# A feed-forward expert computed in two parts by batch element, in a gated cross-attention and mixture-of-experts layer

**Trace summary.** The page is one execution under the profiler, slowest core; times in us unless marked ns, Lnnn a source line. Parts: engine busy times, 40 slices in busy tenths (PEclk is TensorE's granted clock), DMA queues, the critical chain, the costliest instruction groups (busy, mean ns, idle before and its releaser), DMA issues.

```text
span 280.0 us, 5400 instructions; the slowest of 8 cores (278.4 to 280.0 us)
## 1 busy us (share of the span) xinstructions
PE 270.2 (96%) x1993; PEld 184.8 (66%) x1993; DVE 210.8 (75%) x569; ACT 186.5 (67%) x370; POOL 119.6 (43%) x131
## 2 busy tenths in 40 slices
PE   8989989999999999999999999999999899999994
PEld 3477956656766756766666666675455599888882
DVE  6479999998888977988888899997010154746996
ACT  1357306655776756876677566686899758988880
POOL 7395759424912930770680456150240142001540
PEclk9999999999999999999999999999999979999999
DMA  5446929912007005104402500300320000054001
GB/s 124 114 113 137 166 72 188 143 30 85 4 0 212 5 0 160 57 2 102 118 0 52 165 2 1 87 0 0 88 77 0 2 0 0 4 130 172 1 2 37
DMA packets 8837, 18.56 MB, mean 66 GB/s; under 512 B 1791, under 2 KB 4576, under 8 KB 8810
## 3 DMA queue, kind: packets, MB, share of 16 engines
q1 hardware_dynamic: 8810, 18.21, 26.7%
HBM read 11.07 MB, written 2.18 MB: 47 GB/s over the span
## 4 chain that ended last, share of the span: by engine, by line
PE 83%; DVE 10%; ACT 3%; issue 2%; POOL 0%; DVEq 0%; ACTq 0%; POOLq 0%
PE ps_s L523 20%; PE ps_y L604 16%; PE ps_a L571 11%; DVE max_x L1093 6%; PE ps_m L571 4%; PE ps_a L709 3%; PE ps_a L710 3%; PE ps_a L713 3%; PE ps_m L776 3%; PE ps_s L742 2%; PE ps_s L740 2%; PE ps_s L739 2%; PE ps_s L661 2%; PE ps_a L577 2%; ACT probs L924 1%
## 5 line engine op out<-in xcount | busy, mean ns | idle before, releaser
L1093 DVE TENSOR_REDUCE max_x<-ps_a 128x1 f32<-128x400 f32 (+1 forms) x189 | 98.8, 567 | 8.9 <-PE ps_a L571 8.3
L924 ACT ACTIVATE probs<-ps_s 128x512 f32<-128x512 f32 x154 | 80.5, 613 | 21.4 <-PE ps_s L523 21.0
L523 PE MATMUL ps_s<-q,kx 128*128 128x512 f32 x223 | 93.2, 429 | 0.0
L571 PE MATMUL ps_a<-kx,q 128*128 128x400 f32 (+1 forms) x189 | 68.1, 374 | 1.9 <-issue 1.2
L523 PEld LDWEIGHTS ps_s<-q,kx 128*128 128x128 f32 x223 | 41.2, 188 | 26.1 <-ACT probs L924 11.1
L1399 POOL TENSOR_SCALAR q<-q_rows,head_mask 128x512 fp32r<-128x512 f32 (+1 forms) x32 | 47.0, 1486 | 6.0 <-DMA q_rows<-q_parts 6.0
L924 ACT ACTIVATE k_parts<-ps_s 128x512 f32<-128x512 f32 x69 | 36.5, 615 | 9.2 <-PE ps_s L523 8.8
L1093 DVE TENSOR_REDUCE max_x<-ps_m 128x1 f32<-128x400 f32 (+1 forms) x67 | 38.0, 567 | 6.0 <-PE ps_m L571 6.0
L571 PEld LDWEIGHTS ps_a<-kx,q 128*128 128x128 f32 x189 | 35.7, 190 | 9.0 <-DVE max_x L1093 3.2
L604 PE MATMUL ps_y<-probs,v 128*9 128x256 f32 (+1 forms) x576 | 37.0, 380 | 0.1
L1410 POOL TENSOR_SCALAR_AFFINE_SELECT probs<-probs 128x512 f32<-128x512 f32 x11 | 7.0, 638 | 68.2 <-ACT probs L924 68.2
(11 more groups left out here) (210 smaller groups left out, 430.8 us busy)
## 6 DMA issues: line engine op xcount, KB each, us to landing
ctx_in<-in_ffn_w SPq DMA_DIRECT2D x8, 512.0 KB, 4.4
kx<-k_rows SPq DMA_DIRECT2D x12, 232.1 KB, 3.4
kx<-k_parts SPq DMA_DIRECT2D x9, 232.1 KB, 4.8
k_rows<-up_lo SPq DMA_DIRECT2D x3, 512.0 KB, 9.7
q_rows<-q_parts SPq DMA_DIRECT2D x21, 64.0 KB, 2.6
q<-gate_rows SPq DMA_DIRECT2D x2, 512.0 KB, 7.0
probs<-gate_rows SPq DMA_DIRECT2D x2, 512.0 KB, 8.6
q<-shift_t SPq DMA_DIRECT2D x8, 64.0 KB
```

What stands on the lines that cost most here:

```text
L523: pe.matmul(out, chunk, rows, start=True, stop=True).then_inc(scores_ready, 1)
L571: mm = pe.matmul(out[:, 0:width], q_n[:, i, CROSS, qt * P:(qt + 1) * P], kx[:, g, k0:k0 + width], start=True, stop=True)
L924: act.activation(out, score_banks[score_bank(number)].rearrange("p (i n) -> p i n", n=width), ACT.Exp, scale=SCALE).then_inc(exp_done, 1)
L1093: nc.vector.tensor_reduce(out, src, AX_X, ALU.max).then_inc(unit_reduced, 1)
```

**Old kernel.**

| | before |
|---|---|
| median of 3 runs | 281.7 us |
| lowest run | 281.41 us |
| the profiled execution, its time | 281.72 us |
| its span, slowest core (core 1) | 280.0 us, mean granted clock 0.992 |
| its span, core 3 | 279.5 us, mean granted clock 1.000 |
| TensorE matmuls busy | 270.2 us (96%) x1993 |
| VectorE, ScalarE, GpSimd busy | 210.8, 186.5, 119.6 us |
| chain that ended last | TensorE 83%, VectorE 10%, ScalarE 3% |

**Computes.**

```python
x = x + tanh(g_xattn) * xattn(layernorm(x), ctx)        # x: (16, 256, 128)
x = x + tanh(g_ffn) * ffn(layernorm(x))

def ffn(x):                                             # EMB 128, HID 512, E 8, TOPK 2
    logits = silu(x @ rw1 + rb1) @ rw2 + rb2            # the router, "expert 0" in the kernel
    k_logits, k_index = top_k(logits, 2)
    k_prob = softmax(k_logits)
    for e in range(8):                                  # experts 1 to 8 in the kernel
        we = sum(where(k_index == e, k_prob, 0))
        out += we[:, None] * (silu(x @ w1[e] + b1[e]) @ w2[e] + b2[e])
```

**Change tried.**

`HALVED` goes from 2 to 3, so expert 2 is computed on 256 columns for each element. Its first part (up, SiLU, rounded copy, remainder, down) stands between the first element's logits and the second element's first hidden blocks on TensorE; on ScalarE the four SiLUs stand ahead of the copy of the second element's rows, the four rounded copies behind it. Its second part stands where all of expert 2 stood. The SiLUs of the first part wait for the logits of the first element alone. The rest is numbering.

```diff
--- before.py
+++ after.py
@@ -78,7 +78,7 @@
     M, NE = HID // P, E + 1
 
 
-    HALVED = 2
+    HALVED = 3
 
 
 
@@ -105,7 +105,10 @@
         return b * HALVED * M + e * M + m if e < HALVED else B * HALVED * M + (e - HALVED) * M + m
 
     def parts_no(e, m, b):
-        return b * M + m if e == 1 else B * M + (e - HALVED) * M + m
+        return b * (HALVED - 1) * M + (e - 1) * M + m if e < HALVED else B * (HALVED - 1) * M + (e - HALVED) * M + m
+
+    def last_part(e):
+        return B - 1 if e < HALVED else 0
 
 
     UNITS = [("cross", qt, i, kc) for i in range(GROUP) for qt in range(2) for kc in range(QUARTERS)]
@@ -874,26 +877,30 @@
             up(1, 3)
             router_down(0, 0)
             router_down(0, 1)
+            for m in range(M):
+                up(2, m)
             down(1, 0)
             down(1, 1)
             turn_rows(1)
             down(1, 2)
             down(1, 3)
-            for e in range(HALVED):
+            for m in range(M):
+                down(2, m)
+            for e in range(2):
                 for m in range(M):
                     up(e, m, 1)
             for t in range(2):
                 router_down(1, t)
-            for e in range(HALVED, NE):
+            for e in range(2, NE):
                 for m in range(M):
                     if e < E:
-                        up(e, m)
+                        up(e, m, last_part(e))
                     elif m < M - 1:
                         for n in (0, 1) if m == 0 else (m + 1,):
                             up(e, n)
                     if e == 3 and m == 2:
                         transpose_gates()
-                    down(e - 1, m, B - 1 if e == HALVED else 0)
+                    down(e - 1, m, last_part(e - 1))
             for m in range(M):
                 down(E, m)
             turn_sum()
@@ -994,7 +1001,7 @@
                 n, rows = hidden_no(e, m, b), rows_of(e, b)
                 act.wait_ge(up_ready, n + 1)
                 if m == 0 and e == 2:
-                    act.wait_ge(logits_ps, B)
+                    act.wait_ge(logits_ps, b + 1)
                 elif m == 0 and e > 2:
                     act.wait_ge(down_ready, e - 2)
                 act.activation(hid[e % 2][:, m, rows], ps_h[:, (n + 1) % RING_H, 0:rows.stop - rows.start],
@@ -1061,16 +1068,20 @@
                 silu(1, m)
             for m in range(M):
                 hidden_hi(1, m)
+            for m in range(M):
+                silu(2, m)
             rows_hi(1)
-            for e in range(HALVED):
+            for m in range(M):
+                hidden_hi(2, m)
+            for e in range(2):
                 for m in range(M):
                     silu(e, m, 1)
                     if e == 1 and m > 0:
                         hidden_hi(1, m - 1, 1)
-            for e in range(HALVED, NE):
+            for e in range(2, NE):
                 for m in range(M):
-                    silu(e, m)
-                    hidden_hi(*((e, m - 1) if m > 0 else (e - 1, M - 1, B - 1 if e == HALVED else 0)))
+                    silu(e, m, last_part(e))
+                    hidden_hi(*((e, m - 1, last_part(e)) if m > 0 else (e - 1, M - 1, last_part(e - 1))))
                     if e == 2 and m == 0:
                         act.wait_ge(diff_done, 1)
                         act.activation(half_tanh, diff, ACT.Tanh, scale=0.5).then_inc(tanh_done, 1)
@@ -1319,13 +1330,15 @@
             rows_lo(1)
             dve.wait_ge(fb_in, DMA)
             dve.wait_ge(ffn_gate_set, 1)
+            for m in range(M):
+                hidden_lo(2, m)
             for m in range(M - 1):
                 hidden_lo(1, m, 1)
-            for e in range(HALVED, NE):
+            for e in range(2, NE):
                 if e == 2:
                     best_two()
                 for m in range(M):
-                    hidden_lo(*((e, m - 1) if m > 0 else (e - 1, M - 1, B - 1 if e == HALVED else 0)))
+                    hidden_lo(*((e, m - 1, last_part(e)) if m > 0 else (e - 1, M - 1, last_part(e - 1))))
                     if e == 2 and m == 0:
                         probabilities()
                     if e == 2 and m in (1, 2):
```

**Forecast.** The prediction took TensorE on core 1 at about 226 to 242 us as the limit. Work +0.1, gaps -0.4 and +0.2 gave -0.1 us, a possibly spared clock fall -0.2: 281.5 us, range 280.0 to 283.2 us.

**Effect.** The edit cost 0.69% of the run time.

The changed kernel takes 283.23 us (median of 6 runs) where the kernel before took 281.36 us beside it: 1.0069 times as long, with a 95% interval of 1.005 to 1.0088, so about 1.9 us slower. One run on each side (308.98 and 304.89 us) fell into a slower state, in which the cores of a die show a lower granted clock; the medians here count it and the ratio does not.

A forecast was written before the change was run, and what follows sets the result against it.

The forecast's parts named there:

- the sum's third term: TensorE ahead of expert 2's first down blocks: new wait behind the second element's row work, +0.2 us, then engines keep pace.
- The work: Expert 2 on TensorE: 48 matmuls of 256 columns replace 24 of 512, adding about +0.1 us.
- The gap at the transposes: TensorE's 0.38 us wait at the second element's rows goes, as twelve up matmuls now stand ahead: -0.4 us.
- The clock: TensorE, core 1, 228 to 232 us: same fall expected, costing about 1.5 us; some chance of a spared fall.
- The strongest way to the slower side: Wait ahead of expert 2's first down matmuls makes TensorE's clock fall a second time: another 1.5 us, 283.2 us.

**Why the prediction was wrong.**

The prediction was 281.5 us, 0.2 us under the kernel before, with a range of 280.0 to 283.2 us and a chance of 0.95 for a change of under 2%. The changed kernel took 283.23 us, 0.03 us above that range, and was 0.69% slower (0.5% to 0.88%) where slightly faster was forecast.

**The main cause.** The changed kernel is slower because VectorE's remainders of expert 2's first part run at the same time as GpSimd's split of the last expert's weights and are held up by it, and TensorE waits for them. GpSimd starts splitting the last expert's weights when VectorE has written the low part of the second element's rows. Before the change VectorE had nothing to do for the next 4.5 us on core 1 (3.3 us on core 3), and hardly anything was held up. In the kernel before, on core 1, GpSimd's first cast and the next remainder of VectorE, with its idle time:

```profile
228.66 0.61 POOL L1422 CAST up_hi<-ctx_in 128x512 fp32r<-128x512 f32 x1 [2.15 <-DVE q_parts L1163]
```

```profile
232.97 1.00 DVE L1170 TENSOR_TENSOR kx<-probs,q 128x256 fp32r<-128x256 f32 x2 [4.45 <-ACT q L1006]
```

The change put four remainders exactly there. Beside GpSimd they took 3.34 us; with GpSimd's split held back until they were done they took 1.43 us, and the kernel took 281.11 us, the same as before the change (ratio 1.000, 0.9989 to 1.0012). TensorE's gaps at expert 2's first four down blocks came to 1.97 us in the changed kernel, 1.74 us of them for remainders, and to 0.44 us with the split held back, 0.21 us of them for a remainder. The reverse test agrees: with that split moved onto VectorE's busy stretch in the kernel before, that kernel became slower by 0.55% (0.38% to 0.73%).

The section "Who interferes with whom" of the Trainium skill's page "SBUF — State Buffer" describes this: a VectorE instruction with two SBUF inputs takes its second input through the read interface that it shares with GpSimd, and contends with a GpSimd instruction that reads SBUF; the shared port pair is an exclusive lock, and the issue order decides who waits. The trace of the changed kernel agrees: three of the four remainders ended 0.27 to 0.29 us after the end of a GpSimd instruction.

**The step that failed** was the sum's third term, the new stop of TensorE ahead of expert 2's first down blocks: "+0.2 us for the first, then both engines keep pace". The order was seen rightly: the first down block stands behind the second element's rows. But VectorE did not keep pace. It would have, at the 0.36 to 0.38 us that a remainder of 256 columns takes while GpSimd is idle; the prediction gave no duration for it and did not look at GpSimd. The term measured 1.97 us in place of 0.2. The warning stood in the trace of the kernel before, core 1, 228 to 232 us, a stretch that the prediction had read for its clock alone: GpSimd busy for 3.26 us of 4, VectorE for 0.42. It also stood at the end of the same trace, where VectorE's remainder of 512 columns, otherwise 0.69 us, takes 1.78 us while GpSimd adds two tiles:

```profile
270.69 1.78 DVE L1170 TENSOR_TENSOR kx<-k_parts,q 128x512 fp32r<-128x512 f32 x1
```

```profile
270.25 1.68 POOL L1476 TENSOR_TENSOR k_parts<-k_parts,v 128x512 f32<-128x512 f32 x1 [1.29 <-DVE v L1179]
```

**The rest of the term.** Even without GpSimd the stop was 0.44 us and not 0.2: a wait for ScalarE's rounded copy (0.23 us) and one for VectorE's remainder behind it (0.21 us). About as much as the first alone had been counted. With the rows transposed ahead of expert 1's down blocks as well, it was 0.08 us and the kernel took 280.58 us, 0.28% under the kernel before (0.18% to 0.38%), 0.8 us, of which about 0.3 us is there at an equal clock (see the clock below).

**The work**, +0.1 us for 48 matmuls of 256 columns in place of 24 of 512, fits: on cores with a full clock the stretch between the two elements' logits took 10.17 us with the split held back (core 4), 2.95 us more than before, and the stretch behind it took 2.58 us less (44.86 against 47.44 us, means of the eight cores). Of the 0.37 us that remain, -0.38 + 0.44 us are the gap that went and the stop that came, and about 0.2 us two slower restarts, so the halving costs about 0.1 us.

**The gap at the transposes** of the second element's rows, 0.38 us, went as predicted.

**The clock** was the second miss, and a smaller one to the other side. The prediction expected the fall of TensorE's clock, which three of eight cores had in the profiled execution before, to stay on the slowest core. In the five profiled executions the cores with that fall have a mean granted clock of 0.991 to 0.994, all others 0.996 or more. By this mark 45 of 152 cores had it in 19 executions of the kernel before (at least one core in 18 of them), but only 2 of 40 in 5 of the changed kernel and 1 of 80 in 10 with the split held back. It costs 1.15 us in the stretch, where the prediction had put about 1.5 us. It is not the cause of the loss. The cores without it had a mean span of 278.8 us before, 280.8 us after the change, 279.0 us with the split held back and 278.5 us with the rows transposed first as well. So at an equal clock the change costs 2.0 us, and 0.25 us are left with the split held back; the slowest core comes out level there because it no longer has the fall. Why the fall went is not shown.

**The strongest way to the slower side** was named as a second fall of the clock behind the wait, 283.2 us. That the time came out there is luck: core 2 had a single fall, and the other seven were slower without one.

**What to carry to other kernels.**

Before work is moved into an idle stretch of VectorE, look at what GpSimd does in that stretch, and price two-input instructions there by rows in which both ran, not by rows in which one was alone. A GpSimd job with long slack needs a start as much as a deadline: one more wait, which kept it off the stretch where another engine's chain is tight, was worth 2.1 us here (283.23 against 281.11 us). A chain that has just met its producer (rows, rounded copy, remainder) pays each hop once, so count every hop. And when the metric is the slowest core, compare cores at an equal clock as well: two kernels of equal time can differ in their work and in how often a core's clock falls.

**What the runs showed of the hardware.**

Instructions of VectorE on 8 elements suffer as much as long ones: four picks with per-partition scalars took 2.90 us beside GpSimd's subtractions and 0.86 us alone, since one that meets a subtraction waits for its end: the first pick, begun at 237.75, took 1.26 us and ended at 239.01, the subtraction ended at 238.99. The section "Who interferes with whom" of the Trainium skill's page "SBUF — State Buffer" counts this kind of instruction, tensor_scalar, among those that can take the shared ports when their operands meet the conditions of a two-port mode. The waits in the trace agree with that; in which mode the picks ran, no run here shows. GpSimd is held up as well, but less: its casts of 512 columns took 0.74 and 0.81 us against 0.61, its subtractions 1.32 and 1.46 us against 1.28, the latter in the kernel before behind the same trigger. And the clock of TensorE fell on some cores and not on others that ran the same program with the same gaps: before, core 1 was granted 0.62 at 228 to 232 us and core 3 was granted 1.00. Over 19 executions of that kernel 45 of 152 cores had the fall.
